# A graph attention layer in one launch: early signs and compares, early slab loads, s spread in pieces, and another order of TensorE's turns

## The chip, the cores and the metric

One Trainium2 chip, one core. The metric is the device time of one execution in microseconds (us). Engines: PE or TensorE (matmuls and transposes), DVE or VectorE, ACT or ScalarE, POOL or GpSimd, SP or SyncE (here it only issues DMAs).

## The reference, cut to what matters

```
x: [8192,128] f32   adj: [8192,8192] int32 (0 or 1)   W: [128,128]   a: [256,1]
Wh = x @ W
e  = (Wh @ a1)[:,None] + (Wh @ a2)[None,:]       # s_i + t_j
e  = where(e > 0, e, 0.2*e)
e  = where(adj > 0, e, -9e15)
h' = softmax(e, axis=1) @ Wh
out = layernorm(x + elu(h'))                     # over the 128 columns
```

## The kernel before

exp(leaky(s_i + t_j)) splits into a factor of i and one of j, with another pair of factors where the sum is negative. So a row of the attention is (mask and s_i > -t_j) times one set of values plus (mask and not) times another. The values are V = q1*Wh and q2*Wh, each kept as a high and a low f16 part (`high_values` on ScalarE, `low_values` on VectorE, L514 and L713); in quads 1 to 13 of 16 GpSimd makes the f32 products first (`products_of`, L383), in the others eight short instructions on ScalarE and eight on VectorE do it.

adj is read in 256 **slabs** (1 MB each as int32): 16 groups g of 512 rows, 16 slabs m of 512 columns in each; slab n = 16 g + m. Every slab goes through these steps:

- load by DMA into a ring of four (`load_slab`, L319), issued by SP for slabs up to 23, by ScalarE later; load n+4 waits for sign n
- `normalize` (L489), ScalarE: Sign of int32 to one byte
- `pack` (L746), VectorE: puts two slabs (a pair e = n//2) in bits of one word
- `transposes` (L1103), TensorE: turns a pair into PSUM (two places); from pair 16 on a DMA does it
- `compare`: half on VectorE (L765), half on ScalarE (L533): s_i > -t_j as bytes
- `split` and `rest` (L773, L785), VectorE: mask and compare, mask and not
- `products` (L1139), TensorE: 16 blocks (4 chunks by 4 row blocks) of matmuls into acc

Before that stands the prologue: 16 groups of x are loaded, turned on TensorE (`turn_x`, L1043), copied out by ScalarE, multiplied by W and its two products with a (`project_x`, L1052); the halves of the result are kept by VectorE and ScalarE (`keep_wh`). Then come some small reductions (the largest s, t and Wh), the factors q1, q2, alpha, beta, and the s of all rows, which goes to DRAM as 64 lines (L337) and comes back spread over all partitions (L340). A branch on the range of s + t (`path_of`) chooses this fast way; a general one stands in the else parts.

The order of work on each engine is written out by hand. TensorE's `step(p)` (L1155) does product p; in front of it come the sums of Wh (`sum_values`, steps 0 to 7) and the turns of those pairs that `pairs_ahead_of(p)` (L214) names: pair e stands ahead of product 2e-1 up to pair 10, pairs 11 and 12 both ahead of product 20, pair 13 ahead of 22, and so on. `up_to` (L221) says how far signs and packs run ahead: two slabs, growing from slab 21 (signs) and slab 20 (packs). On VectorE a slab of group 0 is compare of the next, pack of the one after, low values, split, rest (L831); in later groups split comes first. At the end of a group ScalarE's `evacuate` (L546, in slab 3 of the next group) and VectorE's `combine` (L794, slab 2) free acc, and product 0 of the next group waits for it.

## Time and profile before

| | |
|---|---|
| time, median of 3 | 1001.87 us (1001.78 to 1002.26) |
| the profiled execution: time, span | 1001.91 us, 1000.1 us |
| TensorE matmul busy | 965.9 us (97%) |
| VectorE busy | 924.6 us (92%) |
| ScalarE busy | 887.9 us (89%) |
| GpSimd busy | 202.4 us (20%) |
| mean granted TensorE clock | 0.992 of full |
| DMA | 301.34 MB, mean 301 GB/s |

Busy time counts what an engine executes, waits not. Matmuls are pipelined, so a TensorE that is busy throughout need not be at its peak. The span is that of the one execution that was traced; its time is what the comparison counts.

### The profile page before, as it was taken

The page shows a single profiled execution, that of the slowest core. Times are in us where ns is not written, and L with a number is a line of the kernel's source. Part 1 is how long each engine was busy: PE and PEld are TensorE (multiplying, and loading weights), DVE is VectorE, ACT ScalarE, POOL GpSimd, SP SyncE. Part 2 cuts the span into 40 slices and gives each one's busy share as a digit, 9 for nine tenths or more (in the row PEclk, how much of TensorE's full clock was granted, in tenths as well). Part 3 has the DMA queues.
Part 4 walks back from the last instruction along what each step waited for, and adds up shares of the span by engine and source line. Part 5 has one row for each costly group of instructions (what it writes and reads, how often), then busy time and mean ns, then how long its engine had stood idle before and what let it go on. Part 6 is the DMA issues. An engine that isn't in the chain of part 4 may idle for free.

```text
span 1000.1 us, 24012 instructions
## 1 busy us (share of the span) xinstructions
PE 965.9 (97%) x9098; PEld 850.9 (85%) x9098; DVE 924.6 (92%) x2379; ACT 887.9 (89%) x1038; POOL 202.4 (20%) x210
## 2 busy tenths in 40 slices
PE   7899779999999999999999999999999999999996
PEld 7798779988888888888888888888888888888885
DVE  5999888799999999999999999999998989999996
ACT  5899999799998999989998998999998988999861
POOL 0244021021311212021221302131131203112131
PEclk9999989999999999999999999999999999999998
DMA  9787799999999999999999999999999999999910
GB/s 293 274 318 245 260 330 342 281 340 323 297 304 301 345 328 326 318 290 351 333 320 317 328 309 327 348 310 321 334 307 319 322 302 311 331 346 321 320 31 27
DMA packets 226341, 301.34 MB, mean 301 GB/s; under 512 B 70256, under 2 KB 95024, under 8 KB 226096
## 3 DMA queue, kind: packets, MB, share of 16 engines
q10 hardware_dynamic: 142992, 251.49, 80.5%
q1 hardware_dynamic: 83232, 48.29, 18.2%
q8 instruction: 73, 1.20, 0.5%
q14 instruction: 44, 0.36, 0.1%
HBM read 280.82 MB, written 4.23 MB: 285 GB/s over the span
## 4 chain that ended last, share of the span: by engine, by line
PE 64%; DMA 12%; DVE 11%; ACT 7%; issue 3%; ACTq 2%; POOL 0%; DVEq 0%; SPq 0%; POOLq 0%
PE acc L1118 30%; PE psT L1121 28%; DMA slabs<-in_adj_dram 11%; ACT mask L494 3%; PE acc L1124 3%; DVE x_sign L768 3%; ACT x_sign L538 3%; ACTq L322 2%; PE acc L1059 1%; DVE shared L781 1%; DVE shared L789 1%; DVE values L719 1%; PE psT L1049 1%; DVE scratch L781 1%; DVE shared L759 0%
## 5 line engine op out<-in xcount | busy, mean ns | idle before, releaser
L1118 PE MATMUL acc<-values,shared 128*128 128x258 f16 x3840 | 858.7, 272 | 4.7 <-DVE scratch L803 2.7
L1121 PE MATMUL psT<-values,shared 128*128 128x258 f16 x3584 | 797.7, 273 | 0.0
L494 ACT ACTIVATE mask<-slabs 128x2048 uint8<-128x2048 int32 x256 | 487.3, 1905 | 53.0 <-DMA slabs<-in_adj_dram 29.4
L1118 PEld LDWEIGHTS acc<-values,shared 128*128 128x128 fp8e4 x3840 | 376.7, 98 | 56.9 <-issue 4.3
L1121 PEld LDWEIGHTS psT<-values,shared 128*128 128x128 fp8e4 x3584 | 343.3, 96 | 52.7
L538 ACT ACTIVATE x_sign<-s_row,steep_t 128x512 uint8<-128x512 f32 x512 | 338.8, 711 | 6.6 <-DVE shared L781 5.3
L768 DVE TENSOR_SCALAR x_sign<-s_row,neg_t 128x512 uint8<-128x512 f32 x512 | 248.9, 527 | 0.0
L789 DVE SCALAR_TENSOR_TENSOR shared<-shared 128x256 int32<-128x256 int32 x448 | 205.8, 500 | 0.0
L781 DVE SCALAR_TENSOR_TENSOR shared<-shared,x_sign 128x256 int32<-128x256 int32 x448 | 186.2, 456 | 4.8 <-issue 2.1
L421 POOL TENSOR_TENSOR scratch<-mean_wh,empty 128x512 f32<-128x512 f32 x15 | 18.4, 1229 | 391.7 <-DVE rden L819 391.7
L762 DVE SCALAR_TENSOR_TENSOR shared<-mask,shared 128x256 int32<-128x256 int32 x118 | 66.8, 566 | 4.1
L1118 PE MATMUL acc<-values,scratch 128*128 128x258 f16 x256 | 60.8, 277 | 8.3 <-DVE scratch L789 8.2
L1124 PE MATMUL acc<-values,shared 128*128 128x129 f16 x512 | 61.0, 225 | 0.0
L1124 PE MATMUL acc<-values,scratch 128*128 128x129 f16 x512 | 61.0, 224 | 0.0
L759 DVE SCALAR_TENSOR_TENSOR shared<-mask,shared 128x256 int32<-128x256 int32 x118 | 60.6, 514 | 0.0
L1124 PEld LDWEIGHTS acc<-values,shared 128*128 128x128 fp8e4 x512 | 51.1, 100 | 3.9
L1124 PEld LDWEIGHTS acc<-values,scratch 128*128 128x128 fp8e4 x512 | 50.7, 99 | 3.8
L427 POOL TENSOR_TENSOR scratch<-scratch,numbers 128x512 f32<-128x512 f32 x15 | 19.3, 1288 | 164.5 <-ACT scratch L566 164.5
L755 DVE SCALAR_TENSOR_TENSOR shared<-mask 128x256 int32<-128x256 int32 x118 | 49.9, 423 | 0.0
L798 DVE SCALAR_TENSOR_TENSOR scratch<-acc,alpha,scratch 128x129 f32<-128x129 f32 x60 | 20.7, 347 | 28.6 <-ACT rest_part L558 28.3
L386 POOL TENSOR_TENSOR values<-shared,q 128x516 f32<-128x516 f32 x26 | 27.6, 1081 | 66.7 <-DVE q L710 32.9
L1118 PEld LDWEIGHTS acc<-values,scratch 128*128 128x128 fp8e4 x256 | 25.6, 100 | 9.3 <-issue 9.3
(121 smaller groups left out, 536.4 us busy)
## 6 DMA issues: line engine op xcount, KB each, us to landing
slabs<-in_adj_dram ACTq DMA_DIRECT2D x464, 512.0 KB, 8.8
slabs<-in_adj_dram SPq DMA_DIRECT2D x48, 512.0 KB, 5.6
values<-in_x_dram SPq DMA_DIRECT2D x16, 256.0 KB, 5.6
scratch<-in_x_dram ACTq DMA_DIRECT2D x16, 256.0 KB, 8.2
s_row<-s_line SPq DMA_DIRECT2D x1, 3840.0 KB, 11.9
out_dram<-scratch ACTq DMA_DIRECT2D x15, 256.0 KB, 11.3
shared<-shared SPq DMA_TRANSPOSE x112, 8.5
out_dram<-scratch SPq DMA_DIRECT2D x4, 64.0 KB, 1.5
```

The source lines that it names most:

```text
L386: nc.gpsimd.tensor_tensor(prod, wh[:, cs, 0:C1], q[:, cs].unsqueeze(2).broadcast_to([P, SC, C1]), ALU.mult).then_inc(prod_ready, 1)
L494: nc.scalar.activation(mask[n % MB], slab[n % RING], ACT.Sign).then_inc(mask_ready, 1)
L538: ins = nc.scalar.activation(above[m % IB][:, c * GROUP:(c + 1) * GROUP], s_row[:, g * GROUP:(g + 1) * GROUP], ACT.Relu, bias=steep_t[:, m ...
L755: nc.vector.scalar_tensor_tensor(pair, high, 1, low, ALU.logical_shift_left, ALU.bitwise_or).then_inc(pack_ready, 1)
L759: nc.vector.scalar_tensor_tensor(pair, low, 2, pair, ALU.logical_shift_left, ALU.bitwise_or).then_inc(join_step, 1)
L762: nc.vector.scalar_tensor_tensor(pair, high, 3, pair, ALU.logical_shift_left, ALU.bitwise_or).then_inc(pack_ready, 1)
L768: ins = nc.vector.tensor_scalar(above[m % IB][:, c * GROUP:(c + 1) * GROUP], s_row[:, g * GROUP:(g + 1) * GROUP], neg_t[:, c0 + c:c0 + c + ...
L781: nc.vector.scalar_tensor_tensor(sides(pos_words(g, n % PB))[:, q], turned_mask(n), SIDE_BITS[n % 2][q], sides(above_words[n % IB])[:, q], ...
L789: ins = nc.vector.scalar_tensor_tensor(sides(neg_words(g, n % PB))[:, q], turned_mask(n), SIDE_BITS[n % 2][q], sides(pos_words(g, n % PB)) ...
L1118: ins = mm(acc[r][:, 0:2 * C1], pos[:, at:at + P], values_of[:, 0:2, :], start=start, stop=stop and apart, skip_group_check=True)
L1121: return mm(neg_acc[r][:, 0:2 * C1], neg[:, at:at + P], values_of[:, 2:4, :], start=start, stop=stop, skip_group_check=True)
L1124: ins = mm(acc[r][:, 2 * C1:3 * C1], neg[:, at:at + P], values_of[:, k, :], start=False, stop=stop and k == 3, skip_group_check=True)
```

## The change

- PE turns x0 first, and waits for W and for a apart.
- ScalarE does the signs of slabs 0 and 1 in four half signs, three in the loop over x groups (g = 9, 11, 13), one behind it. Its compare of slab 0 comes ahead of `high_values(0)`, and signs run three slabs ahead instead of two.
- VectorE does compare 0 and 1 and pack 0 in that loop (g = 8, 11, 13); split and rest of slab 0 come ahead of compare and packs; the row factors' chain (z) moves behind `rest` of slab 0, and `alpha`, `beta` to slab 3 on ScalarE.
- SP loads slabs 4 and 5 ahead of the branch; s comes back in eight pieces, each behind the load of one of slabs 7 to 14.
- GpSimd also makes both products of quad 14 and the first of quad 15, in new rooms (`x_turned`, shared with x_t, and `rest_words`, shared with rest_part).
- The turns: pair 9 ahead of product 16, pair 10 of 19, pair 11 of 21, 12 of 22, 13 of 23, 14 of 25, 15 of 27.

The diff, cut; functions that only move keep their text.

```diff
@@ constants
-    PAIR_LEAD = 4
+    S_FIRST, S_PIECE = 3, 2
+    EARLY = 2
+        x_turned = sb("x_turned", [P, 2 * SC * C1], F32)
+        rest_words = sb("rest_part", [P, RB * C1], F32)
         def prods(m):
-            return [v_words[:, (m + 2) * QW + k * SC * C1:(m + 2) * QW + (k + 1) * SC * C1]
-                    .rearrange("p (c w) -> p c w", w=C1) for k in range(2)]
+            room = (v_words[:, (m + 2) * QW:(m + 3) * QW] if m + 2 < VQ else
+                    x_turned[:, :] if m + 2 == VQ else rest_words[:, :]
+                    ).rearrange("p (k c w) -> p k c w", c=SC, w=C1)
+            return [room[:, k] for k in range(room.shape[1])]
-        WIDE_Q = range(1, VQ - 2)
+        WIDE_Q = range(1, VQ)
+        S_PIECES = (NG - 2) // S_PIECE + 1
+        def turned_ahead_of(e):
+            if e == SLABS // 2 + 1:
+                return SLABS
+            return 2 * e - 1 if e <= LATE_PAIRS else max(2 * e - 3, LATE_PAIRS + e)
         def pairs_ahead_of(p):
-            return [e for e in range(1, NG * SLABS // 2)
-                    if not by_dma(e) and (2 * e - 1 if e <= LATE_PAIRS else max(2 * LATE_PAIRS, 2 * e - PAIR_LEAD)) == p]
+            return [e for e in range(1, NG * SLABS // 2) if not by_dma(e) and turned_ahead_of(e) == p]
-        def up_to(n, lead, ramp):
-            return min(NG * SLABS, n + 1 + min(lead, AHEAD + max(0, n - ramp)))
+        def up_to(n, lead, ramp, base=AHEAD):
+            return min(NG * SLABS, n + 1 + min(lead, base + max(0, n - ramp)))
@@ SP
             for n in range(1, RING):
                 load_slab(sp, n)
+            for n in range(EARLY):
+                sp.wait_ge(mask_ready, n + 1)
+                load_slab(sp, n + RING)
             sp.wait_ge(lines_ready, 1)
             sp.dma_start(s_line[:, :], s_lines[:, :]).then_inc(lines_stored, 16)
-            sp.wait_ge(lines_stored, 16)
-            rest_of_s = s_line[RB:NC, :].rearrange("c p -> (c p)").unsqueeze(0).broadcast_to([P, N - GROUP])
-            sp.dma_start(s_row[:, GROUP:N], rest_of_s).then_inc(srow_landed, 16)
+            def spread_s(k):
+                g0, g1 = 1 + k * S_PIECE, min(NG, 1 + (k + 1) * S_PIECE)
+                part = s_line[g0 * RB:g1 * RB, :].rearrange("c p -> (c p)").unsqueeze(0)
+                sp.dma_start(s_row[:, g0 * GROUP:g1 * GROUP],
+                             part.broadcast_to([P, (g1 - g0) * GROUP])).then_inc(srow_landed, 16)
             with sp.If(path_of(sp) == 1):
-                for n in range(SP_LOADS):
+                for n in range(EARLY, SP_LOADS):
                     sp.wait_ge(mask_ready, n + 1)
                     load_slab(sp, n + RING)
+                    if n == S_FIRST:
+                        sp.wait_ge(lines_stored, 16)
+                    if S_FIRST <= n < S_FIRST + S_PIECES:
+                        spread_s(n - S_FIRST)
@@ ACT
+            def half_sign(n, q):
+                if q == 0:
+                    act.wait_ge(slab_landed[n], 32)
+                ins = nc.scalar.activation(mask[n][:, q], slab[n][:, q], ACT.Sign)
+                if q == 1:
+                    ins.then_inc(mask_ready, 1)
@@ loop over x groups, after keep_wh(g - 1)
+                if g == 9:
+                    half_sign(0, 0)
+                if g == 11:
+                    half_sign(0, 1)
+                if g == 13:
+                    half_sign(1, 0)
             keep_wh(NG - 1)
+            half_sign(1, 1)
             act.wait_ge(lines_turned, 1)
             nc.scalar.copy(s_lines[:, :], p_lines).then_inc(lines_ready, 1)
-            normalize(0)
+            normalize(2)
             act.wait_ge(bias_ready, 2)
             ... q1, q2
-            normalize(1)
             act.wait_ge(srow_copied, 1)
             act.wait_ge(steep_ready, 1)
+            compare(0, 0, 0)
@@ high_values
+                for k, q in enumerate((q1, q2)):
+                    if m in WIDE_Q and k < len(prods(m)):
+                        act.wait_ge(prod_ready, 2 * (m - WIDE_Q[0]) + k + 1)
+                        ins = nc.scalar.copy(V[:, m * SC:(m + 1) * SC, 2 * k, :], prods(m)[k])
+                    else:
+                        ... four short ones
@@ ACT group
-                    elif first:
+                    if first and m == 3:
                         factors()
-                    compare(g, m, g * SLABS + m)
+                    if not first or m:
+                        compare(g, m, g * SLABS + m)
-                    for i in range(up_to(n - 1, NORM_LEAD, NORM_RAMP), up_to(n, NORM_LEAD, NORM_RAMP)):
+                    for i in range(up_to(n - 1, NORM_LEAD, NORM_RAMP, AHEAD + 1), up_to(n, NORM_LEAD, NORM_RAMP, AHEAD + 1)):
@@ DVE loop over x groups
+                if g == 3:
+                    ... neg_t of the first eight chunks
+                if g == 8:
+                    dve.wait_ge(srow_copied, 1)
+                    compare(0, 0, 0)
+                if g == 11:
+                    compare(0, SC, 1)
+                if g == 13:
+                    pack(0)
+            def row_factors():
+                ... z08, zmin, zmax, moved here from ahead of the branch
@@ DVE group
-                    if not first:
+                    if not first or m == 0:
                         split(g, n)
-                    if m + 1 < SLABS:
+                    if first and m == 0:
+                        rest(g, n)
+                        row_factors()
+                    if first and m == 0:
+                        pass
+                    elif m + 1 < SLABS:
                         compare(g, (m + 1) * SC, m + 1)
-            for m in range(AHEAD):
-                pack(m)
-            compare(0, 0, 0)
+            pack(1)
             low_values(0)
@@ PE
-            pe.wait_ge(w_in_landed, 32)
+            turn_x(0)
+            pe.wait_ge(w_in_landed, 16)
             nc.tensor.transpose(p_wh[0][0][:, 0:D], w_in[:, 0:D], ident[:, :]).then_inc(wt_ready, 1)
-            turn_x(0)
+            pe.wait_ge(a_in_landed, 16)
             pe.wait_ge(wt_copied, 1)
```

## Rows read from the trace of the kernel before

**Rows 1.** Stretches: from:to, length, busy us (count) by engine, clock, DMA share, GB/s.
```profile
100.00:150.00 50.00, 39.00 (x473) 35.54 (x474) 41.50 (x117) 49.55 (x67) 5.70 (x6) 0.93 0.86 295
150.00:980.00 830.00, 827.31 (x7598) 721.75 (x7596) 786.74 (x2013) 752.05 (x840) 164.99 (x160) 1.00 1.04 311
```
**Rows 2.** Order of time, TensorE: start, duration, instruction, idle before it and releaser.
```profile
39.22 0.39 PE L1109 MATMUL psT<-ident_h,packed 128*128 128x128 f16 x4
...
44.33 0.27 PE L1118 MATMUL acc<-values,scratch 128*128 128x258 f16 x1 [3.28 <-DVE scratch L789]
...
121.17 0.27 PE L1118 MATMUL acc<-values,shared 128*128 128x258 f16 x1 [2.04 <-DVE scratch L798]
...
139.19 0.40 PE L1109 MATMUL psT<-ident_h,shared 128*128 128x128 f16 x4 [2.74 <-DVE shared L762]
...
142.43 0.61 PE L1109 MATMUL psT<-ident_h,shared 128*128 128x128 f16 x4 [2.85 <-DVE shared L762]
...
152.37 0.39 PE L1109 MATMUL psT<-ident_h,shared 128*128 128x128 f16 x4
...
167.47 0.39 PE L1109 MATMUL psT<-ident_h,shared 128*128 128x128 f16 x4
```
**Rows 3.** TensorE in product 20: one of the slow wide matmuls.
```profile
147.15 0.42 PE L1118 MATMUL acc<-values,shared 128*128 128x258 f16 x1
```
**Rows 4.** ScalarE, slabs 14 to 18: a `high_values`, the compare after it, the first evacuation.
```profile
99.95 2.44 ACT L527 ACTIVATE values<-shared,q 128x129 f16<-128x129 f32 x8
102.30 1.32 ACT L538 ACTIVATE x_sign<-s_row,steep_t 128x512 uint8<-128x512 f32 x2
...
119.77 0.35 ACT L557 ACTIVATE scratch<-acc,beta 128x129 f32<-128x129 f32 x1
```
**Rows 5.** VectorE in group 0: waits for signs, low values, compares with and without GpSimd.
```profile
45.97 0.43 DVE L759 SCALAR_TENSOR_TENSOR packed<-mask,packed 128x256 int32<-128x256 int32 x1 [0.52 <-ACT mask L494]
...
46.77 1.29 DVE L719 TENSOR_TENSOR values<-values 128x516 f16<-128x516 f32 x2
...
51.10 0.42 DVE L755 SCALAR_TENSOR_TENSOR packed<-mask 128x256 int32<-128x256 int32 x1 [0.23 <-ACT mask L494]
...
90.67 1.56 DVE L768 TENSOR_SCALAR x_sign<-s_row,neg_t 128x512 uint8<-128x512 f32 x2
...
99.83 0.86 DVE L768 TENSOR_SCALAR x_sign<-s_row,neg_t 128x512 uint8<-128x512 f32 x2
...
105.80 2.19 DVE L722 SCALAR_TENSOR_TENSOR values<-shared,q,values 128x129 f16<-128x129 f32 x8
```
**Rows 6.** The start: a's load (chain), x0's landing (issued at 0.75), the first projection.
```profile
1.22 3.82 DMA a_in<-in_L_gnn_a_dram
...
DMA to landing us min/median/max: 3.4/3.4/3.4
...
7.37 1.94 PE L1059 MATMUL acc<-w_in,x_t 128*128 128x130 f32 x8
```
**Rows 7.** ScalarE behind the x loop: the first sign, and q2.
```profile
31.38 1.91 ACT L494 ACTIVATE mask<-slabs 128x2048 uint8<-128x2048 int32 x1
...
33.67 0.33 ACT L505 ACTIVATE q<-neg_t,stat 128x64 f32<-128x64 f32 x1
```
**Rows 8.** One turn of the x loop: ScalarE's keep and copy, TensorE's projection from it.
```profile
21.30 0.38 ACT L474 COPY shared<-acc 128x260 f32<-128x260 f32 x1 [0.31 <-PE acc L1059]
...
21.74 0.59 ACT L468 COPY x_t<-psT 128x512 f32<-128x512 f32 x1
...
22.87 1.06 PE L1059 MATMUL acc<-w_in,x_t 128*128 128x130 f32 x8
```
**Rows 9.** GpSimd's two products of a quad, and the slowest compare after slab 16.
```profile
94.31 2.05 POOL L386 TENSOR_TENSOR values<-shared,q 128x516 f32<-128x516 f32 x2 [2.76 <-DVE values L719]
...
149.67 2.29 DVE L768 TENSOR_SCALAR x_sign<-s_row,neg_t 128x512 uint8<-128x512 f32 x2
```
**Rows 10.** Waits from 140 to 980 us: who for whom, us in total, times, longest.
```profile
ACT mask L494 <- DMA slabs<-in_adj_dram: 28.5, 44, 2.8
```

More of the change, by code:

```diff
@@ L126, in gat_kernel @@
         above_words = [x_sign[:, :].bitcast(I32)[:, k * W4:(k + 1) * W4] for k in range(IB)]
-        x_t = [sb(f"x_t{k}", [P, GROUP], F32) for k in range(2)]
+        x_t = [x_turned[:, k * GROUP:(k + 1) * GROUP] for k in range(2)]
         q1 = sb("q1", [P, NC], F32)
@@ L264, in gat_kernel @@
         z_ready = sem("z_ready")
+        z_step = sem("z_step")
         q_ready = sem("q_ready")
@@ L544, in _, with factors, high_values @@
             act.wait_ge(steep_ready, 1)
+            compare(0, 0, 0)
+            def factors():
+                act.wait_ge(z_ready, 2)
+                nc.scalar.activation(alpha[:, :], zmin[:, :], ACT.Exp).then_inc(q_ready, 1)
+                nc.scalar.activation(beta[:, :], zmax[:, :], ACT.Exp, scale=-1.0).then_inc(q_ready, 1)
+            def high_values(m):
+                if m == 0:
+                    act.wait_ge(qs_ready, 4)
+                if m - 2 in WIDE_Q:
+                    act.wait_ge(low_parts, m - 1)
+                for k, q in enumerate((q1, q2)):
[3 more added lines that the diff above has]
+                    else:
+                        for c in range(m * SC, (m + 1) * SC):
+                            ins = nc.scalar.activation(V[:, c, 2 * k, :], wh[:, c, 0:C1], ACT.Copy, scale=q[:, c:c + 1])
+                    ins.then_inc(high_act, 1)
+            act.wait_ge(xt_ready, NG)
+            high_values(0)
             def evacuate(g):
@@ new lines, in _, with low_values @@
+            dve.wait_ge(qs_ready, 4)
+            def low_values(m):
+                cs = slice(m * SC, (m + 1) * SC)
+                for k, q in enumerate((q1, q2)):
+                    dve.wait_ge(high_act, 2 * m + k + 1)
+                    if m in WIDE_Q and k < len(prods(m)):
+                        ins = nc.vector.tensor_tensor(V[:, cs, 2 * k + 1, :], prods(m)[k], V[:, cs, 2 * k, :], ALU.subtract)
+                    else:
+                        for c in range(m * SC, (m + 1) * SC):
+                            ins = nc.vector.scalar_tensor_tensor(V[:, c, 2 * k + 1, :], wh[:, c, 0:C1], q[:, c:c + 1],
+                                                                 V[:, c, 2 * k, :], ALU.mult, ALU.subtract)
+                ins.then_inc(low_parts, 1)
@@ L847, in group @@
                         pack(i)
-                    if first:
-                        if m:
-                            low_values(m)
+                    if first and m:
+                        low_values(m)
                         split(g, n)
-                    rest(g, n)
+                    if not first or m:
+                        rest(g, n)
                     if first and m == SLABS - 1:
@@ L1021, in _ @@
             with dve.Else():
-                dve.wait_ge(srow_landed, 16)
                 dve.wait_ge(low_parts, 1)
```

150 lines of the change are left out of this document (61 added, 89 removed).

## The prediction

> **What bounds the kernel now.** The stretches come first. From 150 to 980 us TensorE is busy 827.3 of 830 us [rows 1]: that part is TensorE's own work, and nothing in the change alters its matmuls. From 100 to 150 us it is busy only 39.0 of 50, while ScalarE is busy 49.5 [rows 1]. So what can be won lies before 150 us, and it counts only if TensorE reaches the products of slab 22 sooner; I forecast that one moment, since from there the same work follows.
>
> TensorE's waits say who delays it. It waits 3.28 us for `rest` of slab 0, 2.04 for `combine` of group 0, and then twice, 2.74 and 2.85, in front of turned pairs, released by VectorE's `pack` [rows 2]. These two are made by the order: both the turns of pair 11 and of pair 12 stand ahead of product 20, and pair 12 needs the pack of slab 25, which VectorE does only after the split of slab 22. Behind these waits the clock is at the lower level, 1.2 GHz: a wide matmul takes 0.42 us against 0.27 [rows 2, 3], until about 147.5 us. Product 20 starts near 142.7 and ends near 148.7, where 3.67 us is the usual length.
>
> Between 44 and 100 us VectorE has no gap longer than 0.52 us and sets the pace, (99.83 - 90.67)/2 = 4.58 us per slab [rows 5]. From 100 us ScalarE sets it: from 99.95 to the evacuation of group 0 at 119.77 it does two `high_values` of 2.4 us and five times compare and sign, (19.8 - 4.8)/5 = 3.0 us each, without a gap [rows 4].
>
> **The change part by part.** I follow it in four stretches; a plus is later, a minus earlier, all against the profiled execution of 1001.9 us (span 1000.1, so 1.8 us lies around it; the median of the runs, 1001.87, is the same).
>
> *Start.* TensorE now waits until a has landed, 1.22 + 3.82 = 5.04 us, turns W and x0, and begins to project at 7.37 [rows 6]. After the change x0 is turned as soon as it lands, 0.75 + 3.4 = 4.15 us; its four transposes end at about 5.1 to 5.3, W then goes as now, and the product with a needs only VectorE's copy. The 0.9 us of x0 leave the path but for what its turn delays W: I take -0.4 (bounds -0.9 and 0).
>
> *Inside the x loop.* ScalarE gets three half signs there. A whole sign takes 1.91 [rows 7], so a half is between 0.95 and 1.1. The copy of x_t starts 0.06 us after the keep before it and ends at 22.33, and TensorE needs it at 22.87: 0.54 us of room [rows 8]. A half sign in front of it leaves 0.5 us of delay for TensorE, and ScalarE's 0.31 idle in every turn lets it catch up within the two blocks to the next one: 3 x 0.5 = +1.5 (bounds 0.9 and 1.8). VectorE's two early compares (0.86 a pair [rows 5]) and one pack of 0.42 also go into this loop; TensorE needs a VectorE keep only a block and a turn later, over 1 us of room, so I cost them at nothing; if that cover were gone they would cost 0.3 each. The loads of slabs 4, 5 are two issues on SP behind slab 3, in time in which the queue has nothing else. Sum at the end of the loop: +1.1 (0 to +1.8).
>
> *From there to `low_values` of slab 1.* Now it starts at 46.77 [rows 5]. After, without the shift above: the last half sign (1.05) and the full sign of slab 2 stand ahead of q1, q2 on ScalarE, which then end at about 34.4 instead of 34.0 [rows 7]. VectorE's scaling of q follows at 34.7 to 35.4, the shortened scalar chain to 35.9, `pack(1)` to 36.8; `high_values(0)` on ScalarE runs 35.7 to 38.1 behind compare 0, `low_values(0)` until 39.3; TensorE turns pair 0 at 39.2, behind its sums, as now [rows 2]; split and rest (an estimate of 0.7 each, half of what stands between two compares less packs and low values) end at 41.1; the moved z chain ends at about 42.0 (it takes 0.6 without GpSimd, 2.1 beside it); pack 2 to 42.4, compare 2 to 43.3, pack 3 to 44.1. The wait of 0.52 for the sign of slab 3 and that of 0.23 before pack 4 [rows 5] go, as ScalarE has both signs done early and slab 4 is in the ring. So 46.77 becomes 44.1 to 44.6, with the +1.1 45.3, and with the 0.23 VectorE is 1.7 us ahead (1.0 to 2.6). The pace up to slab 13 stays VectorE's, so the 1.7 stays. TensorE's 3.28 us wait nearly goes and its clock should stay up; that saves it 4 us, but it only finds VectorE's pace sooner. The eight pieces of s carry the same 3.84 MB between the slab loads, each 0.5 MB. SP's new wait for the stored lines stands behind load 7, some 6 us after they are stored, so nothing queues behind it; the last piece goes with load 14, and its readers come in group 1. `alpha` and `beta` (0.4 us) move to slab 3 on ScalarE, which has that much to spare while VectorE sets the pace.
>
> *Slabs 14 to 18, ScalarE's stretch.* Counted from 99.95 in the old time. `high_values(14)` becomes two casts, the second of them waiting for GpSimd, 1.35 us instead of 2.35 (99.95 to 102.30 [rows 4]); `high_values(15)` one cast and four short ones, 1.9 instead of 2.35, all with the same signs and compares. 119.77 becomes 118.35: -1.4. VectorE's low values shrink too (8 short ones 2.19 us, 2 wide ones 1.29 [rows 5]), and GpSimd's product pair takes 2.05 us [rows 9], during which VectorE's compare takes up to 0.7 more (1.56 and 0.86 [rows 5]); VectorE then ends `rest(15)` at 113.0 instead of 115.1, so ScalarE remains the later one. Product 16 starts 1.4 us after the evacuation as now [rows 2, 4]: at 119.7 less 1.7 = 118.0, against 121.17. That is -3.2 in total.
>
> The compare with GpSimd beside it is the one VectorE row that changes here. The Trainium skill ("SBUF — State Buffer", Who interferes with whom) says that two-port forms such as `tensor_scalar` block on GpSimd for a whole instruction, while an instruction with at most one SBUF input does not contend. In this group split and rest read PSUM and one SBUF operand; by that rule the single product of quad 15 passes behind them free, and without it this stretch would be 0.7 us longer on VectorE, still earlier than ScalarE's. For the compare the trace agrees: 1.56 us beside GpSimd, 0.86 without.
>
> *Slabs 16 to 21, the reordered turns.* Now from 121.17 to the turns of pair 13 at 152.37 is 31.2 us [rows 2]. The work in it is six products and three turned pairs. Two slabs with one turn take (167.47 - 152.37)/2 = 7.55 us [rows 2], so 22.65 us. After the change pair 11 stands before product 21 and pair 12 before product 22, each where its pack is just done. What can be late next: split 22 waits for the turns at step 21, then split, compare, two or three packs and rest, 0.7 + 0.9 + 1.3 + 0.7 = 3.6 us, with GpSimd's epilogue beside it up to 4.2, against a product of 3.67. I add 0.7 (0 to 1.5). ScalarE runs one sign further ahead, so signs are not late: sign 24 now comes in step 22, while VectorE packs it in step 21. So 31.2 becomes 23.35: -7.85.
>
> **Sum:** -3.17 - 7.85 = -11.0 us, 1001.9 to **990.9**. The separate ends give 1001.9 - 12.7 = 989.2 and 1001.9 - 8.6 = 993.3.
>
> **The rivals.**
> *The clock falls at slab 16.* Now product 15 ends near 119 and TensorE sits idle 2.04 us without falling; 3.28 and 2.74 + 2.85 let it fall [rows 2, 3]. In my schedule product 15 ends 116.9, the turns of pair 9 stand at 118.2 and product 16 starts at 119.7 (all less 1.7): 2.4 us idle, cut in two. If it falls, some 11 of 16 blocks take 0.43 instead of 0.23 (a block is three matmuls, 3.67/16): +2.2, 993.1. The Trainium skill ("TensorE: Matmul & The Clock Gate", Part 1) holds that the low level is the default and activity releases it, which agrees with the two falls.
> *The head start is given back.* The DMA share is 1.04 from 150 to 980 us [rows 1] and ScalarE waited 44 times, 28.5 us in all, for a slab [rows 10]. If the loads set the steady pace, TensorE would wait for them later and only the slabs loaded early would count, 2 x 1 us: 1000. Against it: TensorE idles only 2.7 us there, all of it for `combine`.
> *The turns do not give their part.* If VectorE or ScalarE is late at slabs 19 to 21, half of the 7.85 stays: 995.
> *The other side, lockstep of turns and VectorE.* From pair 11 to 15 the turn now comes one slab or two later than VectorE could use it. If each time the slowest forms meet, compare 2.29 us as at 149.67 [rows 9], split and rest blocked to 1.6 each, three packs 1.3, turns 0.4, the chain is 7.2 us or more against 3.9, +3.3 for each of five pairs, 16.5: 1001.9 - 11 + 16.5 = 1007. It decides for slower from a chain of 6.1 us. Against it: after slab 16 such a compare stands once in a while, and VectorE's lead of four slabs normally takes it.
>
> **How the numbers follow.** The forecast case 0.60; the clock 0.17; head start given back 0.08; turns at half 0.11; lockstep 0.04. The first's own range is 988.5 to 992.5. For eight in ten I take 986.5 to 997: it holds the first, the clock and the half case; the low end allows for ends that fall together and a start that warms up sooner. A measurement of this kernel can tell 0.2%, 2 us. Slower than that has 0.04, within it 0.05 (most of the third case ends there, some of it wins more), faster 0.91.
>
> **What would show it.** Right: a first product at about 42 to 43 us with no slow matmuls after it; VectorE without a gap up to slab 13; the evacuation of group 0 near 116.7; product 16 near 118; the waits in front of turns gone and the turns of pair 13 near 141.5; TensorE over 99% busy from 150 on. Each half sign shows as a matmul gap of 0.5 us in the x loop. Wrong: slow matmuls behind slab 16, ScalarE waiting for slabs for much longer than 28 us, or TensorE idling in front of products 22, 24 and 26 for over a microsecond each.

## The result, and the profile after

The changed kernel takes 993.58 us (median of 5 runs, 991.27 to 995.82) against 1001.87: ratio 0.9909, interval 0.9883 to 0.9935. It is faster by 8.3 us, where 11.0 were forecast. Its profiled execution took 991.27 (span 989.4), 2.3 under its median, so the trace alone shows more gain than a usual run has.

The stretches of the kernel after (columns as in [rows 1]):
```profile
100.00:150.00 50.00, 46.49 (x610) 43.33 (x609) 42.75 (x116) 48.54 (x55) 8.15 (x8) 1.00 0.92 313
150.00:980.00 830.00, 825.71 (x7532) 719.69 (x7530) 790.21 (x2038) 748.95 (x848) 165.00 (x162) 1.00 1.03 308
```
TensorE is busy 7.5 us longer between 100 and 150 than in [rows 1], with a granted clock of 1.00 of full for 0.93. The long part is alike, with a DMA share of 1.03 for 1.04.

TensorE in order of time, to be held against [rows 2]:
```profile
7.26 1.94 PE L1115 MATMUL acc<-w_in,x_turned 128*128 128x130 f32 x8
...
42.32 0.27 PE L1176 MATMUL acc<-values,scratch 128*128 128x258 f16 x1 [0.75 <-DVE scratch L844]
...
115.91 0.40 PE L1167 MATMUL psT<-ident_h,packed 128*128 128x128 f16 x4 [1.03 <-DVE packed L729]
...
117.50 0.27 PE L1176 MATMUL acc<-values,shared 128*128 128x258 f16 x1 [1.19 <-DVE scratch L853]
...
136.05 0.38 PE L1167 MATMUL psT<-ident_h,shared 128*128 128x128 f16 x4
...
139.94 0.39 PE L1167 MATMUL psT<-ident_h,shared 128*128 128x128 f16 x4
...
178.40 0.27 PE L1176 MATMUL acc<-values,shared 128*128 128x258 f16 x1 [0.76 <-DVE scratch L853]
```
The first product waits 0.75 where it waited 3.28. Product 16 starts at 117.50 (121.17 before). The turns of pairs 11 and 12 (136.05, 139.94) have no wait in front of them; in [rows 2] they had 2.74 and 2.85. Product 22 follows the turns of pair 12 at 140.16. Before, it stood at 152.59 with pair 13 already turned; with that turn (0.22) added it is 140.38 now. The head start is 12.2 us.

The other two engines, VectorE at slabs 1 and 2, and ScalarE's evacuation of group 0, against [rows 5] and [rows 4]:
```profile
45.03 1.29 DVE L800 TENSOR_TENSOR values<-values 128x516 f16<-128x516 f32 x2
...
49.39 1.29 DVE L800 TENSOR_TENSOR values<-values 128x516 f16<-128x516 f32 x2
...
116.36 0.34 ACT L599 ACTIVATE scratch<-acc,beta 128x129 f32<-128x129 f32 x1
```
The row of the kernel before at slab 2:
```profile
51.45 1.29 DVE L719 TENSOR_TENSOR values<-values 128x516 f16<-128x516 f32 x2
```
At slab 1 VectorE is 1.74 us earlier (46.77), at slab 2 2.06; ScalarE evacuates 3.41 earlier (119.77).

From product 22 to the end of the span the kernel before takes 1000.1 - 152.59 = 847.5 us, the one after 989.4 - 140.38 = 849.0. By the medians (time less the 1.8 us around the span) it is 847.5 and 993.58 - 1.8 - 140.6 = 851.2, with product 22 between this trace's 140.4 and the 140.9 of a second one. So in a usual run about 3.7 us of the head start are lost again. This is an estimate: it takes product 22 of the kernel before from its one trace, and the cut version of that kernel below, with the same code up to slab 31, has it 1.3 us later. TensorE's waits from 150 to 980 us in the trace of after (2.7 us before, all for `combine`):
```profile
PE acc L1176 <- DVE scratch L858: 3.3, 5, 1.1
PE acc L1176 <- DVE scratch L853: 0.8, 1, 0.8
PE acc L1176 <- DVE shared L844: 0.3, 1, 0.3
```
They stand at the changes of group: VectorE's `combine` is late because ScalarE's evacuation is. Two theories for that were tested. **A**: ScalarE's own order of work, signs first and the evacuation at the group's slab 3, sets the place of the group change. **B**: the slab loads keep the DMA engines busy throughout (a share of 1.03); late slabs make ScalarE late wherever TensorE is ahead.

At the first such change ScalarE is the late one. Before, it came to the evacuation of group 1 with 3.86 us to spare; after, it works without a gap and VectorE waits 2.72 for it. The row of the kernel before:
```profile
187.19 0.37 ACT L557 ACTIVATE scratch<-acc,beta 128x129 f32<-128x129 f32 x1 [3.86 <-PE acc L1124]
```
and of the kernel after:
```profile
177.27 0.35 ACT L599 ACTIVATE scratch<-acc,beta 128x129 f32<-128x129 f32 x1
...
177.90 0.35 DVE L853 SCALAR_TENSOR_TENSOR scratch<-acc,alpha,scratch 128x129 f32<-128x129 f32 x1 [2.72 <-ACT rest_part L600]
```
This speaks for A at slab 32. At 293 us, the next change at which TensorE waits, ScalarE's rows carry a slab's landing just ahead:
```profile
285.44 1.91 ACT L536 ACTIVATE mask<-slabs 128x2048 uint8<-128x2048 int32 x1 [0.84 <-DMA slabs<-in_adj_dram]
...
289.82 1.91 ACT L536 ACTIVATE mask<-slabs 128x2048 uint8<-128x2048 int32 x1 [0.81 <-DMA slabs<-in_adj_dram]
291.64 0.35 ACT L599 ACTIVATE scratch<-psT,beta 128x129 f32<-128x129 f32 x1
```
and VectorE then waits 2.71, TensorE 0.72. This speaks for B.

### The profile page after: what moved, and what is told of

Its sections match the earlier page's. It is cut to its first block, busy times and chain, and to the rows that moved or that the text cites. A ratio compares the mean times of both kernels' runs of the same rounds, so it can differ in the third digit from the quotient of the medians.

```text
span 989.4 us, 24012 instructions
## 1 busy us (share of the span) xinstructions
PE 962.6 (97%) x9098; PEld 847.9 (86%) x9098; DVE 923.6 (93%) x2371; ACT 883.5 (89%) x1031; POOL 205.1 (21%) x213
## 4 chain that ended last, share of the span: by engine, by line
PE 62%; ACT 12%; DMA 11%; DVE 7%; issue 5%; ACTq 3%; POOL 0%; DVEq 0%; POOLq 0%
PE acc L1176 30%; PE psT L1179 28%; DMA slabs<-in_adj_dram 10%; ACT mask L536 5%; ACT x_sign L554 5%; ACTq L336 3%; PE acc L1182 2%; DVE x_sign L735 2%; PE acc L1115 1%; DVE shared L836 1%; DVE shared L844 1%; DVE values L800 1%; PE psT L1105 1%; PE psT L1157 1%; DVE shared L726 0%
## 5 line engine op out<-in xcount | busy, mean ns | idle before, releaser
L536 ACT ACTIVATE mask<-slabs 128x2048 uint8<-128x2048 int32 x254 | 483.8, 1905 | 51.4 <-DMA slabs<-in_adj_dram 25.3
L844 DVE SCALAR_TENSOR_TENSOR shared<-shared 128x256 int32<-128x256 int32 x448 | 201.9, 491 | 0.0
L836 DVE SCALAR_TENSOR_TENSOR shared<-shared,x_sign 128x256 int32<-128x256 int32 x448 | 183.3, 450 | 3.1 <-DMA shared<-shared 2.0
L729 DVE SCALAR_TENSOR_TENSOR shared<-mask,shared 128x256 int32<-128x256 int32 x118 | 69.7, 591 | 4.0
L726 DVE SCALAR_TENSOR_TENSOR shared<-mask,shared 128x256 int32<-128x256 int32 x118 | 65.0, 551 | 0.0
L1182 PE MATMUL acc<-values,shared 128*128 128x129 f16 x512 | 59.0, 221 | 0.0
L1182 PEld LDWEIGHTS acc<-values,scratch 128*128 128x128 fp8e4 x512 | 49.9, 97 | 3.4
L460 POOL TENSOR_TENSOR veps<-mv,numbers 128x4 f32<-128x4 f32 x15 | 4.3, 284 | 142.8 <-DVE mv L883 142.8
```

What stands on the lines that cost most here:

```text
L536: nc.scalar.activation(mask[n % MB], slab[n % RING], ACT.Sign).then_inc(mask_ready, 1)
L726: nc.vector.scalar_tensor_tensor(pair, low, 2, pair, ALU.logical_shift_left, ALU.bitwise_or).then_inc(join_step, 1)
L729: nc.vector.scalar_tensor_tensor(pair, high, 3, pair, ALU.logical_shift_left, ALU.bitwise_or).then_inc(pack_ready, 1)
L836: nc.vector.scalar_tensor_tensor(sides(pos_words(g, n % PB))[:, q], turned_mask(n), SIDE_BITS[n % 2][q], sides(above_words[n % IB])[:, q], ...
L844: ins = nc.vector.scalar_tensor_tensor(sides(neg_words(g, n % PB))[:, q], turned_mask(n), SIDE_BITS[n % 2][q], sides(pos_words(g, n % PB)) ...
L1182: ins = mm(acc[r][:, 2 * C1:3 * C1], neg[:, at:at + P], values_of[:, k, :], start=False, stop=stop and k == 3, skip_group_check=True)
```

## The experiments

The kernel before has a median of 1001.81, 1002.55 and 1003.24 us in the three groups in which the runs were made (e1 to e4; e6, e7, e9, e11; e13 to e16). Ratios are against it in the same group. "Product 22" below has the turns made equal, as above.

**The changed kernel again** (no edit).

> The changed kernel itself, once more. Theory A (the front of the kernel gains 12 us in every execution and the steady part then loses a varying 0 to 4 us at the group changes, where product 0 waits for combine): product 22 again starts within 0.3 us of 140.2, and the span differs from one execution to the next only by TensorE's idle time after 150 us (4.3 us in the profiled execution of the change, 2.7 in that of before); the median stays at 993 to 994. Theory B (the front itself varies): product 22 starts a microsecond or more away from 140.2, and TensorE's idle time after 150 us is again near 4.3.

993.34 us (992.36 to 995.36), ratio 0.9904 [0.9878, 0.993]. Its x loop ends at 32.35 for 31.87, and everything up to product 22 (140.9) is later by that 0.5: the loop's own spread, outside of what was expected. The waits behind 150 us sum to 4.5 us, again at changes of group: at slab 32 as before, and then mostly at other ones (406.9, 578.0, 693.3, 751.5, 810.1). So the same program has its waits at other places from one execution to the next.

**The old places of the turns**, all else changed:
```diff
-            if e == SLABS // 2 + 1:
-                return SLABS
-            return 2 * e - 1 if e <= LATE_PAIRS else max(2 * e - 3, LATE_PAIRS + e)
+            return 2 * e - 1 if e <= LATE_PAIRS else max(2 * LATE_PAIRS, 2 * e - 4)
```


> The changed kernel with the old places of the turns (pair 9 ahead of product 17, pairs 11 and 12 both ahead of 20, 13 ahead of 22). Theory A (the order makes the two waits): TensorE waits at step 20 for the packs of slabs 23 and 25, 1.3 and 2.9 us, so it comes to product 22 4.7 us later than in the change, and 7.0 if the clock falls behind the waits: 998 to 1001 where the change has 993.6. Rival (the waits came from late signs, which now run a slab further ahead): no wait over 1 us in front of turns, at most 1.5 us later than the change.

998.9 us (995.42 to 1001.55), ratio 0.9956 [0.9937, 0.9976]. TensorE of this kernel:
```profile
135.88 0.40 PE L1165 MATMUL psT<-ident_h,shared 128*128 128x128 f16 x4 [2.73 <-DVE shared L727]
...
139.13 0.61 PE L1165 MATMUL psT<-ident_h,shared 128*128 128x128 f16 x4 [2.85 <-DVE shared L727]
```
Both waits are back at their old size (the first was expected at half, as VectorE was thought to be further ahead), and the second transposes at the lower clock. Product 22 is at 149.4, 3.2 earlier than before the change and 9.0 later than after it. At slab 32 there is no wait.

**The new places of the turns alone**, in the kernel before:
```diff
-                    if not by_dma(e) and (2 * e - 1 if e <= LATE_PAIRS else max(2 * LATE_PAIRS, 2 * e - PAIR_LEAD)) == p]
+                    if not by_dma(e) and turned_ahead_of(e) == p]      # turned_ahead_of as in the change
```


> The kernel before with only the new places of the turns. Theory A: TensorE starts product 16 at 121.2 as before, has no wait in front of turns, keeps its clock, and starts product 22 about 7.2 us earlier than before (near 145.4): 994.5 to 995.5 if the steady part takes the same. Rival (order alone moves the wait to the rest of slabs 20 to 22, since signs are late without the longer lead): waits of 1 us or more at products 20, 21, 22 and a gain of 3 us or less.

996.61 us (994.55 to 999.83), ratio 0.9935 [0.9909, 0.9961]. Product 22 stands at 143.9, 8.7 earlier (7.2 expected). Then two waits that no other kernel has so large:
```profile
152.38 0.28 PE L1122 MATMUL acc<-values,shared 128*128 128x258 f16 x1 [1.01 <-DVE shared L793]
...
185.21 0.37 PE L1122 MATMUL acc<-values,shared 128*128 128x258 f16 x1 [2.88 <-DVE scratch L802]
...
188.16 0.42 PE L1122 MATMUL acc<-values,shared 128*128 128x258 f16 x1
```
Here ScalarE had two slabs landing late (1.63 and 1.38 us) ahead of that evacuation, and the clock fell behind the wait, as the 0.42 us shows. The two parts add up: 3.2 + 8.7 = 11.9 us at product 22, where together they give 12.2; in the time -2.9 and -5.2 make -8.1, where together -8.5 were measured in that group.

**Quads 14 and 15 narrow again**:
```diff
-        WIDE_Q = range(1, VQ)
+        WIDE_Q = range(1, VQ - 2)
```


> The changed kernel with quads 14 and 15 made by the eight short instructions again. Theory A (ScalarE sets slabs 14 to 18): evacuation of group 0 at 117.8 instead of 116.4, product 16 at 119.0 instead of 117.5, everything behind it 1.2 to 1.5 us later, so 995. Rival (VectorE sets that stretch, and GpSimd's extra products slow its compares by what the low values save): product 16 within 0.4 us of 117.5, time as the change.

995.88 us (993.66 to 996.65), ratio 0.9925 [0.9894, 0.9957]. TensorE of this kernel:
```profile
116.31 0.40 PE L1167 MATMUL psT<-ident_h,packed 128*128 128x128 f16 x4 [1.03 <-DVE packed L729]
...
118.61 0.27 PE L1176 MATMUL acc<-values,shared 128*128 128x258 f16 x1 [1.90 <-DVE scratch L853]
...
119.33 0.42 PE L1176 MATMUL acc<-values,shared 128*128 128x258 f16 x1
```
Product 16 is 1.1 later (1.5 expected). Behind it the clock falls: from 119.33 the matmuls take 0.42, and the next turned pair comes 12.6 us behind product 16 where it is 11.0 in the changed kernel. The clock rival of the prediction exists, at 1.6 us. In this trace TensorE had been idle 1.03 and 1.90 us; the eight traces of the changed kernel and its variants that have 1.03 and 1.19 us there (within 0.02) all kept the clock. That the longer wait is what lost it is not shown, since a wait of 2.04 us did both in other traces (last section). The median is 2.3 us above the changed kernel's, but the two intervals overlap.

**The signs of slabs 0 and 1 whole and behind the x loop**, slab 0 packed with slab 1, and the store of s ahead of the loads of slabs 4 and 5 (cut):
```diff
@@ SP
+            sp.wait_ge(lines_ready, 1)
+            sp.dma_start(s_line[:, :], s_lines[:, :]).then_inc(lines_stored, 16)
             ... loads of slabs 4 and 5 (the store of s stood behind them)
@@ ScalarE
-                if g == 9:
-                    half_sign(0, 0)
-                if g == 11:
-                    half_sign(0, 1)
-                if g == 13:
-                    half_sign(1, 0)
             keep_wh(NG - 1)
-            half_sign(1, 1)
@@
-            normalize(2)
+            normalize(0)
             ... q1, q2, normalize(1), copies of factors, then normalize(2)
@@ VectorE
-                if g == 13:
-                    pack(0)
+            pack(0)
             pack(1)
```


> The changed kernel with the signs of slabs 0 and 1 taken back out of the x loop (whole, behind it, as in the kernel before), the sign of slab 2 behind them, and slab 0 packed with slab 1. The early compares of slabs 4 and 5, the s pieces and the new turn places stay. Theory A (the signs between blocks only move ScalarE's work, and VectorE decides the front): the x loop ends about 1.0 us earlier (31.3 for 32.35 or so), the first product comes within 0.5 us of the changed kernel's, low_values(1) near 45.0, ScalarE is some 3 us later at slab 1 but has caught up at its evacuation of group 0; product 16 at 117.5 +-0.5 and the median within 1 us of 993.5. Rival (the half signs carry the front): the first product waits for slab 0's packing as before (3.3 us idle), low_values(1) at 46.5 to 46.8, product 16 1.5 to 3 us later, median 995 to 997.

993.0 us (991.65 to 999.33), ratio 0.9918 [0.9888, 0.9949]: no difference that can be measured. The x loop ends at 30.64, 1.2 earlier than in the changed kernel. VectorE's low values of slab 1:
```profile
44.73 1.29 DVE L792 TENSOR_TENSOR values<-values 128x516 f16<-128x516 f32 x2
```
That is 0.3 earlier than the 45.03 above, and product 16 is at 117.23. So the signs between the blocks bring nothing: what they cost in the loop is about what they save behind it. What is left for VectorE's lead are its early compares, the moved scalar chain and the early loads; these were not taken apart.

**The pieces of s in one stretch**, ahead of the slab loads:
```diff
+            sp.wait_ge(lines_stored, 16)
+            for k in range(S_PIECES):
+                spread_s(k)
@@ in the loop over slab loads
-                    if n == S_FIRST:
-                        sp.wait_ge(lines_stored, 16)
-                    if S_FIRST <= n < S_FIRST + S_PIECES:
-                        spread_s(n - S_FIRST)
```


> The changed kernel with its eight pieces of s issued one behind the other ahead of the slab loads, in place of one between two slab loads. Theory A (the spread's pieces cost the front nothing): first product, low_values(1) and product 16 within 0.3 us of the changed kernel, median 993.5 +-0.8. Rival (pieces in one stretch hold back slab loads, and the spreading in pieces is a part of the 2 us that VectorE is ahead): slabs 6 to 8 land later, ScalarE or VectorE shows a wait for slabs of 1 us or more ahead of 60 us, product 16 at 118.5 or later, median 994.5 to 997.

995.27 us (991.11 to 996.71), ratio 0.991 [0.9881, 0.9938]. The x loop ends 0.28 later, product 16 (117.78) 0.28 later: the front is the same, and the spreading in pieces buys nothing there. The median is 1.7 higher, in the range that the rival named, but the rival's sign (product 16 at 118.5 or later) is missing, the ratio is the changed kernel's, and TensorE's waits behind 150 us are 7.3 us in this trace; this is inside the spread.

**The first two evacuations one slab earlier**, and `combine` of group 0 with them. The turns of pair 9 go back ahead of product 17, one step later than in the changed kernel (the expectation has them two steps earlier, which the edit does not do):
```diff
-            if e == SLABS // 2 + 1:
-                return SLABS
@@ ScalarE
-                    if m == 3 and not first:
+                    if m == (2 if g <= 2 else 3) and not first:
                         evacuate(g - 1)
@@ VectorE
-                    if m == 2 and not first:
+                    if m == (1 if g == 1 else 2) and not first:
                         combine(g - 1)
```


> The changed kernel with the evacuation of group 0 and its combine one slab earlier (ScalarE's rest at the group's slab 2 for 3, VectorE's combine at slab 1 for 2, the turn of pair 9 two steps earlier), and the evacuation of group 1 one slab earlier too. Theory A (ScalarE, which runs without a gap to its evacuation of group 1, gives the head start back at slab 32; the place of the evacuation decides): product 16 near 114.9 for 117.5, product 22 near 137.7 for 140.2, evacuation of group 1 near 174.3 for 177.3, no wait of TensorE at slab 32; median 990 to 991.5. Rival (the head start is given back by the long part's own pace, wherever ScalarE evacuates): product 22 2.5 earlier, yet the waits after 180 us grow by as much, median 993 to 994. Second rival: VectorE, whose combine comes a slab earlier, is late with packing slabs 17 to 19 and TensorE waits 1 to 2 us there: 992 to 994.

994.03 us (989.65 to 997.08), ratio 0.9908 [0.9878, 0.9938]. Product 16 follows product 15 without a wait, near 114.9, and the wait at slab 32 is gone, as A says; product 22 is some 1.8 earlier, at 138.6. Yet the time is the same. TensorE's waits from 150 us:
```profile
PE acc L1174 <- DVE scratch L856: 7.0, 9, 2.1
PE psT L1165 <- DVE shared L842: 0.8, 1, 0.8
PE acc L1174 <- DVE shared L842: 0.2, 1, 0.2
```
8.0 us where the changed kernel has 4.3: more head start, more of it given back, at group changes far behind the edit. That is the rival's reading, and A does not give it. The second rival, VectorE late because its `combine` comes earlier, may have a small part: 0.8 us of wait stand in front of turns at 150 us.

**The second evacuation alone one slab earlier**, tried twice:
```diff
-                    if m == 3 and not first:
+                    if m == (2 if g == 2 else 3) and not first:
                         evacuate(g - 1)
```


> The changed kernel with one edit: ScalarE evacuates group 1 one slab earlier (at slab 2 of group 2, for slab 3). The front is untouched: product 16 at 117.5 to 118.0, product 22 at 140.2 to 140.7. Theory A (ScalarE's place at slab 32 caps the head start): the wait for combine(1) at slab 32 (0.76) goes, and the waits at the later group changes stay; median 0.5 to 1 us lower, 992.6 to 993. Rival (the give-back is spread over the long part and is not ScalarE's place): the 0.76 reappears at a later group change, median 993.3 +-0.3.

990.72 us (989.32 to 994.58), ratio 0.9881 [0.9855, 0.9907]: lower than either theory had it, though its trace has the same waits as the changed kernel's (4.1 for 4.3). So it was run again.

> Once more the changed kernel with ScalarE's evacuation one slab earlier at the second group change only, which came to 990.72 us (989.32 to 994.58) before where the changed kernel has 993.3 to 993.6. If the one edit is worth its wait and the slack behind it: 990.7 +-0.7 again. If that was chance: 993.0 +-0.7, as the traces of the two kernels (991.33 and 991.27, with 4.1 and 4.3 us of waits behind 150 us) would say.

994.27 us (992.37 to 996.75), ratio 0.9907 [0.9891, 0.9923]. The 990.7 is put down to chance; the twelve runs together have a median of 992.7. In both, the wait at slab 32 is gone, and 4.1 and 8.4 us of waits are found later. The second trace has one of 2.68 us which takes the clock with it:
```profile
695.05 0.27 PE L1176 MATMUL acc<-values,shared 128*128 128x258 f16 x1 [2.68 <-DVE scratch L858]
695.16 0.38 PE L1179 MATMUL psT<-values,shared 128*128 128x258 f16 x1
695.33 0.42 PE L1176 MATMUL acc<-values,shared 128*128 128x258 f16 x1
```

**Every evacuation from the second on one slab earlier**:
```diff
-                    if m == 3 and not first:
+                    if m == (3 if g == 1 else 2) and not first:
                         evacuate(g - 1)
```


> The changed kernel with ScalarE's evacuation one slab earlier (slab 2 for slab 3) at every group change from the third group on. The front is untouched. Theory A (ScalarE's place at the group changes gives the head start back): all waits for combine behind 150 us (3.3 to 4 us) go, median 989.5 to 990.5, about 3.5 under the changed kernel and 12 under the kernel before. Theory B (the slab loads set the long part's pace; a wait removed at one place comes back at another): ScalarE's waits for slabs grow and TensorE waits for packed or split slabs in place of combine, 3 to 4 us in all, median 992.5 to 994.

991.97 us (990.4 to 994.04), ratio 0.9891 [0.9873, 0.9908]. No wait for `combine` is left behind 150 us; the listed ones are 1.4 us for `rest`. But the span is 989.7 all the same, with product 22 at 140.5. The rest stands in small gaps which no row marks: once a group, some 57.1 us apart, a matmul starts 0.27 us behind the one before it where the usual distance is 0.11 (14 times 0.16 = 2.2 us, the price of evacuating in front of the sign). From product 22 to the end it is 849.2 us, for the changed kernel's 849.0. The median is 1.4 to 1.6 us under the changed kernel's two, the best of these kernels, but the intervals overlap widely, so it is not shown to be better. This run settles neither theory: the waits for `combine` went as A says, the median lies between A's 989.5 to 990.5 and B's 992.5 to 994, and the waits that B expected elsewhere are 1.4 us for 3 to 4.

**Lighter loads**, in the changed kernel and in the one before. The second load of every slab from 32 on brings half its rows; the bytes of a slab fall to three quarters, so part of the adjacency is an earlier slab's:
```diff
+                hs = 1 if n >= 2 * SLABS and q == 1 else 2
-                eng.dma_start(slab[k][:, q, :, :], adj_pairs[:, 2 * g + q, :, m * SC * P:(m + 1) * SC * P]
+                eng.dma_start(slab[k][:, q, 0:hs, :], adj_pairs[:, 2 * g + q, 0:hs, m * SC * P:(m + 1) * SC * P]
```


> The changed kernel with the second load of every slab from 32 on cut to half its rows (three quarters of the bytes of a slab; the rest of the buffer keeps an earlier slab's entries, so part of the adjacency is read stale). Everything else stays. The front to 130 us is the changed kernel's, product 22 at 140.2 to 140.7. Theory B (the head start is given back because the slab loads run at the DMA engines' full rate, so late slabs make ScalarE late at the group changes): ScalarE's waits for slabs (25 us in 36 waits) go to under 5 us, TensorE's waits behind 180 us go to under 0.8 us, median 987.0 to 988.5. Theory A (ScalarE's own order of work at the group changes gives it back): the waits at the group changes stay at 3 to 4 us, median 993 +-0.7. If B holds, the pair with the kernel before cut in the same way differs by 11 to 12.2 us.

> The kernel before the change with the same cut of the loads from slab 32 on (part of the adjacency read stale). Theory B (the load rate decides the long part only once TensorE runs ahead): before, TensorE waits only 2.7 us behind 150 us, so at most this is gained: median 999.5 to 1001.5, product 22 at 152.4 +-0.5 as before. Theory A: 1001.8 +-0.7, unchanged. If the load rate slowed TensorE in another way too (rows of matmuls themselves longer), both cut kernels would be shorter by more than their waits.

After: 986.81 us (986.46 to 987.11). Before: 998.75 us (996.76 to 999.69). The medians differ by 11.9 us. In the two traces product 22 stands at 140.7 and 153.9 (152.4 +-0.5 expected), 13.2 apart, and the spans differ by 13.1: all of the head start arrives. The long part of the changed kernel with light loads:
```profile
150.00:980.00 830.00, 825.46 (x7537) 720.35 (x7534) 794.53 (x2055) 750.12 (x853) 167.34 (x164) 1.00 0.85 238
```
The DMA share is 0.85 for 1.03, 238 GB/s for 308. What ScalarE waits for from 180 to 980 us in the changed kernel:
```profile
ACT mask L536 <- DVE shared L729: 25.0, 16, 2.4
ACT mask L536 <- DMA slabs<-in_adj_dram: 24.7, 36, 2.7
```
and with light loads:
```profile
ACT mask L537 <- DVE shared L730: 32.7, 27, 2.0
```
No wait for a slab is left on ScalarE, and none of TensorE behind 150 us; ScalarE's order, to which A puts them down, is untouched. The instructions themselves are not faster: ScalarE is busy 750.1 us for 749.0 in this stretch, TensorE 825.5 for 825.7. From product 22 to the end it is 844.0 us, in the cut kernel before 843.9 (its pair 13 is turned at 153.66). The changed kernel's 849.0 are these 844.0, the 4.3 us of waits and 0.7. B is shown in this: the full loads are what gives back the missing part of the head start. What about them does it is open. Half a slab took 9.1 us from issue to landing in the median, and 4.4 and 5.1 with light loads; whether the rate binds, or this time together with a ring of only four slabs, was not taken apart, and a deeper ring was not tried.

B's sum for the kernel before was too small (0.4 to 2.4 us expected, 3.1 measured against 1001.87 and 4.5 in that group): even without the head start the full loads cost more than the 2.7 us of waits that its trace showed. They carry much of the spread too: five runs of the light changed kernel lie within 0.65 us, five of the full one within 4.5. In the light kernel before 2.9 us of spread are left. Three of its six executions, the traced one among them, have a mean granted clock of 0.990 and take 999.2 to 999.7 us, three have 0.992 and take 996.8 to 998.3. In the traced one the clock fell behind the 2.04 us wait at slab 16, behind which it stayed up in the trace of [rows 2]: the next turned pair comes 5.3 us behind product 16, where it was 3.7. That is why product 22 is late here.

## Why the prediction was right or wrong

**Right: what binds, and where.** The gain lies before 150 us, in the two parts named; each alone gives what it gives together with the other (3.2 and 8.7 us at product 22).

**The start** was put at -0.4 and is -0.11. x0 landed at 4.18 as worked out, but its four transposes hold TensorE until W's turn starts at 5.06, where it had started at 5.08 behind the wait for a. The arrival of a left the path and the turn of x0 took its place whole.

**The x loop** was put at +1.1 and is +1.02. The half sign takes 1.06 us and delays TensorE by 0.39, not 0.5; less gained at the start, less lost here. ScalarE at the first of them:
```profile
21.10 0.38 ACT L509 COPY shared<-acc 128x260 f32<-128x260 f32 x1 [0.31 <-PE acc L1115]
21.37 1.06 ACT L501 ACTIVATE mask<-slabs 128x1024 uint8<-128x1024 int32 x1
22.33 0.58 ACT L495 COPY x_turned<-psT 128x512 f32<-128x512 f32 x1
```
That these signs save anything was implied and is not shown: moved back behind the loop they give the same time.

**VectorE's lead** was put at 1.7 and is 2.06 (49.39 for 51.45). The low values of slab 1 came at 45.03 for the forecast 45.3.

**ScalarE's stretch** was put at -1.4 and is -3.41 + 2.06 = -1.35. The evacuation came at 116.36 for 116.7, product 16 at 117.50 for 118.0. How VectorE fared beside GpSimd's pair of products and the single one (two views of the kernel after, GpSimd and VectorE):
```profile
96.60 2.05 POOL L413 TENSOR_TENSOR x_turned<-shared,q 128x516 f32<-128x516 f32 x2 [2.30 <-DVE values L800]
101.41 1.05 POOL L413 TENSOR_TENSOR rest_part<-shared,q 128x516 f32<-128x516 f32 x1 [2.76 <-DVE values L800]
...
97.11 0.74 DVE L844 SCALAR_TENSOR_TENSOR scratch<-psT,scratch 128x256 int32<-128x256 int32 x2
97.77 1.56 DVE L735 TENSOR_SCALAR x_sign<-s_row,neg_t 128x512 uint8<-128x512 f32 x2
...
101.92 0.74 DVE L844 SCALAR_TENSOR_TENSOR scratch<-psT,scratch 128x256 int32<-128x256 int32 x2
102.58 0.87 DVE L735 TENSOR_SCALAR x_sign<-s_row,neg_t 128x512 uint8<-128x512 f32 x2
```
The `rest` takes 0.74 with GpSimd beside it or not; the compare beside the pair takes 1.56, the one behind the single product 0.87. The rule that the prediction took from the Trainium skill ("SBUF — State Buffer", Who interferes with whom), that an instruction with at most one SBUF input does not contend while `tensor_scalar` can be blocked, agrees with these rows, and the 0.7 us priced for the rule's failing did not come.

**The turns** were put at -7.85, with 0.7 of stall in it, and gave -8.54: 31.42 us from product 16 to product 22 before ([rows 2], 121.17 to 152.59), 22.88 after. VectorE and ScalarE were never late there, so the stall that was allowed for is the miss, and it is small. Up to product 22 the sum was 11.0 and is 12.2.

**The clock** did not fall: 1.03 and 1.19 of idle at slab 16 for the 2.4 in two parts that the prediction had feared. The rival was real all the same, as the kernel with the narrow quads shows, at 1.6 us for the 2.2 that it was priced at. Its condition was not: the prediction took 2.04 us as a wait that keeps the clock, and the same wait lost it in the light kernel before. The Trainium skill ("TensorE: Matmul & The Clock Gate", Part 1) holds that the low level is the default and activity releases it; the falls seen here all stand behind idle time, which agrees.

**The step that failed** is the one that the forecast time took for granted: that "from there the same work follows" in the same time. The rival "the head start is given back" was given 0.08 as an all-or-nothing case, with the objection that TensorE idled only 2.7 us in the long part. That objection reads a wait of the kernel before as if it would stay: the 2.7 us were what was left with TensorE 12 us later. The row that speaks for the rival was in [rows 10], 28.5 us of ScalarE's waits for slabs, and in the DMA share of [rows 1]. The right size lay between the two cases: some 3.7 us of 12 in a usual execution. So 11.0 was made of a front 1.2 too small and a long part 3.9 too good; that the forecast came within 2.7 us owes something to these two errors of opposite sign. The sign that the prediction named for this rival, waits for slabs of much longer than 28 us, did not come either: from 140 to 980 us they are 25.3 us in 37 waits in the changed kernel's trace. What changed is what such a wait does once TensorE is ahead. The other rivals fell: the turns gave all of theirs, and no lockstep formed. The bounds that the stretches show add up to gains of 12.6 and 9.5 us, not to the 12.7 and 8.6 of the sum; the forecast itself does not depend on them.

## What to carry to other kernels

In this kernel a head start before the long steady part was worth its full size only once the loads behind it were lighter. Where the DMA engines are busy throughout and a consumer still waits for landings, count a part of the head start as lost (here about 3.7 of 12 us), and test it by cutting the bytes, not only by moving the waits: with one or two evacuations moved, the waits came back at other group changes, and with nearly all of them moved the waits went but the long part was no shorter. And an order of turns or transposes written out by hand is to be held against the moment at which each operand is made; two waits in front of turned pairs were worth more here than all of the earlier front.

## What the runs showed of the hardware

TensorE's waits behind 150 us change from one execution to the next, in place and in sum: 4.3, 4.5, 4.1 and 5.2 us in the traces of the changed kernel, its second run, the one with the second evacuation early and the one with the signs behind the loop (991.27, 992.36, 991.33 and 991.97 us), 7.3 and 8.4 in those with s in one stretch and the early evacuation again (995.27 and 996.75). With lighter loads the spread of the changed kernel's time falls from 4.5 to 0.65 us: in this kernel it comes with the full loads.

TensorE's clock after idle time: the length of the wait alone does not decide. It stayed up behind 2.04 us (kernel before), 2.13 (two early evacuations), 2.43 (second evacuation again) and 2.62 (old places of the turns). It fell behind 2.04 (light kernel before), 2.68, 2.88 and 3.28, each time with matmuls of 0.42 us for 0.27 behind it. Two pairs of rows, first from the light kernel before, where it fell, then from the kernel with the old turns, where it stayed:
```profile
120.55 0.27 PE L1119 MATMUL acc<-values,shared 128*128 128x258 f16 x1 [2.04 <-DVE scratch L799]
121.95 0.42 PE L1119 MATMUL acc<-values,shared 128*128 128x258 f16 x1
...
117.87 0.27 PE L1174 MATMUL acc<-values,shared 128*128 128x258 f16 x1 [2.62 <-DVE scratch L851]
121.09 0.27 PE L1174 MATMUL acc<-values,shared 128*128 128x258 f16 x1
```
So one trace in which a wait kept the clock does not show that it will keep it. The fall behind the 2.68 us cost another 1.6 or so: 15 starts 0.22 apart for 0.11.

An ACTIVATE on ScalarE from int32 to uint8 takes 1.06 us for 1024 elements per partition and 1.90 for 2048: cutting it in two costs 0.2.
